# A graph layer and a sparse mixture of experts in one kernel: expert tiles of 96 rows instead of 128

### Which function is being tuned?

```python
# x: 3327 x 128, adj: 3327 x 3327 (0/1), 64 experts, 128 -> 256 -> 128, the best 2 of 64 for each token
def gnn(features, adj, Wq, Wk):
    Qn, Kn = cos_normalize(features @ Wq.T), cos_normalize(features @ Wk.T)
    att = softmax(where(adj > 0, Kn @ Qn.T, -9e15), axis=1)
    return 0.5 * (att @ features) + 0.5 * features

def ffn(x, Wr, br, W1, b1, W2, b2):
    topk_logits, topk_idx = top_k(x @ Wr + br, 2)
    gates = softmax(topk_logits, axis=1)
    combine = zeros((T, 64)).at[arange(T)[:, None], topk_idx].add(gates)
    for e in range(64):
        h = relu(x @ W1[e] + b1[e])
        out = out + combine[:, e:e + 1] * (h @ W2[e] + b2[e])
    return out

x = x + gnn(layernorm(x), adj, Wq, Wk)
x = x + ffn(layernorm(x), ...)
```

### What does the change do?

Tiles have 96 rows instead of 128, so the worst case is 132 tiles instead of 115, and the ring has 8 slots instead of 12 (16 full turns and 4 tiles, instead of 9 and 7). The table is longer than 128 entries, so its columns are computed in two halves. TensorE reads W2 in place, with the address in a register that it loads itself once per turn, and VectorE's copy of W2 is gone. A token's result goes to scratch row `p * 26 + t` instead of `t * 128 + p`, so that loading back is contiguous for each partition; the row that no token fills is written at the start from zeros instead of by a memset at the end. The padding in front of each region is 96 rows.

```diff
+TILE = 96
-CAP = NPAD + P
+CAP = NPAD + TILE
-FTILES = (2 * N_TOK + N_EXP * (P - 1)) // P
-RING = 12
+FTILES = (2 * N_TOK + N_EXP * (TILE - 1)) // TILE
+RING = 8
...
+        def load_results(eng):
+            for k in range(RING):
+                eng.wait_ge(ysc_s[k], (TURNS + (k < REST)) * 16)
+            for h, (t0, t1) in enumerate(CHUNKS):
+                for c in range(2):
+                    src = yt[c * NPAD:(c + 1) * NPAD, :].rearrange("(p t) d -> p t d", t=TILES)
+                    eng.dma_start(y_sb[c][:, t0:t1, :], src[:, t0:t1, :]).then_inc(y_in_s[h][c], 16)
...
-            sp.dma_start(xs.rearrange("(e r) d -> r e d", r=CAP)[0:P],
-                         padrow[:, None, :].to_broadcast([P, N_EXP, ROW]))\
+            sp.dma_start(xs.rearrange("(e r) d -> r e d", r=CAP)[0:TILE],
+                         padrow[0:TILE, None, :].to_broadcast([TILE, N_EXP, ROW]))\
               .then_inc(padw_s, 16)
+            for c in range(2):
+                sp.dma_start(yt[c * NPAD + N_TOK:(c + 1) * NPAD, :], padrow[0:NPAD - N_TOK, 0:D])\
+                  .then_inc(ypad_s, 16)
...
-                        sp.dma_start(xg[:, c, :], xs[ds(rows[c - c0], P), :]).then_inc(xg_s[c], 16)
+                        sp.dma_start(xg[0:TILE, c, :], xs[ds(rows[c - c0], TILE), :]).then_inc(xg_s[c], 16)
...
-                    src = yt[c * NPAD:(c + 1) * NPAD, :].rearrange("(t p) d -> p t d", p=P)
-                    sp.dma_start(y_sb[c][:, t0:whole, :], src[:, t0:whole, :]).then_inc(y_in_s[h][c], 16)
...
-            link(pool.iota(dest[:, :, :], [[NPAD, 2], [P, TILES]], base=0, channel_multiplier=1))
+            link(pool.iota(dest[:, :, :], [[NPAD, 2], [1, TILES]], base=0, channel_multiplier=TILES))
...
-                        in_=ys[:, c, :], in_offset=None, bounds_check=YT_ROWS - 1, oob_is_err=False)\
+                        in_=ys[0:TILE, c, :], in_offset=None, bounds_check=YT_ROWS - 1, oob_is_err=False)\
...
-                nc.tensor.transpose(xtp[c % 2][:, 0:P], xg[:, c, 0:D], id32[:, :]).then_inc(xtp_s, 1)
+                nc.tensor.transpose(xtp[c % 2][:, 0:TILE], xg[0:TILE, c, 0:D], id32[0:TILE, 0:TILE]).then_inc(xtp_s, 1)
...
-                    last = mm(hp[c % 2][h][:, 0:P], w1s[:, c % 2, P * h:P * h + P], xt[:, c % 2, :],
+                    last = mm(hp[c % 2][h][:, 0:TILE], w1s[:, c % 2, P * h:P * h + P], xt[:, c % 2, 0:TILE],
...
-                    last = mm(yp[c % 2][:, 0:D], ht[:, c % 2, h, :], w2s[:, c % 3, P * h:P * h + P],
+                    last = mm(yp[c % 2][0:TILE, 0:D], ht[:, c % 2, h, 0:TILE], w2_sb[:, ds(e * HID + P * h, P)],
...
             def tiles_turn(it, n):
+                experts = load_entries(pe, expert_regs, it * RING, -(-n // 4) * 4, N_EXP - 1)
                 for c in range(n):
...
-            link(V.tensor_scalar(cnti[:, :], cnt, float(P - 1), None, ALU.add))
-            link(V.tensor_scalar(nti[:, :], cnti[:, :], 7, None, ALU.arith_shift_right))
+            link(V.tensor_scalar(cnti[:, :], cnt, float(TILE - 1), 2731.0, ALU.add, ALU.mult))
+            link(V.tensor_scalar(nti[:, :], cnti[:, :], 18, None, ALU.arith_shift_right))
+            for g in range(2):
+                link(V.tensor_scalar(ind2, cin[:, :], row, None, ALU.is_gt))
+                link(V.scalar_tensor_tensor(ind, cex[:, :], row, ind2, ALU.is_le, ALU.mult))
+                link(pick(0, iota_e[:, :]))
+                link(pick(2, last_row[:, :]))
+                link(pick(3, ind))
+                V.scalar_tensor_tensor(c_(1), c_(3), sback[:, g:g + 1], c_(2), ALU.mult, ALU.add).then_inc(tv_s, 1)
...
-            def pick_w2(it, c, e):
-                if not isinstance(it, int) or it * RING + c >= 3:
-                    dve.wait_ge(yp_s, it * RING + c)
-                V.tensor_copy(w2s[:, c % 3, :], w2_sb[:, ds(e * HID, HID)]).then_inc(w2s_s, 1)
```

More of the change, by code:

```diff
@@ L124, in gnn_moe_program @@
         padx = sb("padx", [P, TILES], fp32)
-        srow = sb("srow", [P, 1], fp32)
-        sback = sb("sback", [P, 1], fp32)
+        srow = sb("srow", [P, 2], fp32)
+        sback = sb("sback", [P, 2], fp32)
         m_half = sb("m_half", [P, 4], fp32)
@@ L154, in gnn_moe_program @@
         gf = g_sb[:, :, :, :].rearrange("p a t d -> p (a t d)")
[L155 to L158, removed]
+        ntf, cin, cex, ends, last_row = (gf[:, n * N_EXP:(n + 1) * N_EXP] for n in range(5))
+        cnti, nti = (gf[:, n * N_EXP:(n + 1) * N_EXP].bitcast(i32) for n in (5, 6))
+        inds = [[p32[:, g, n * N_EXP:(n + 1) * N_EXP] for n in range(3)] for g in range(2)]
+        tv = sb("tv", [P, 2, 4], fp32)
+        table = plo[0:1, 0:2, :].rearrange("o s n -> o (s n)").bitcast(i32)
         combt = gf[0:N_EXP, 0:4 * P].rearrange("p (s u n) -> p s u n", s=2, u=2)
@@ L165, in gnn_moe_program @@
         ht = p32f[:, 6 * P + 4:10 * P + 4].rearrange("p (s h n) -> p s h n", s=2, h=2)
-        w2s = phi[:, 0:3, :].rearrange("p r n -> p (r n)").bitcast(fp32).rearrange("p (s n) -> p s n", s=3)
         rings = big[:, 5 * NPAD:]
@@ L214, in gnn_moe_program @@
         lgb_s = sem("logits_biased")
-        ypad_s = sem("y_padding_made")
+        ypad_s = sem("y_padding_written")
         stats_s = sem("stats_made")
@@ L267, in gnn_moe_program @@
         w1s_s = sem("w1_picked")
-        w2s_s = sem("w2_picked")
         hp_s = sem("hidden_made")
@@ L383, in load_turn @@
                     some = min(4, n - c0)
-                    rows = load_entries(sp, row_regs[c0:], it * RING + (P + c0), some, XS_ROWS - P)
+                    rows = load_entries(sp, row_regs[c0:], it * RING + (2 * P + c0), some, XS_ROWS - TILE)
                     for c in range(c0, c0 + some):
                         wait_scattered(sp, it, c)
-                        sp.dma_start(xg[:, c, :], xs[ds(rows[c - c0], P), :]).then_inc(xg_s[c], 16)
+                        sp.dma_start(xg[0:TILE, c, :], xs[ds(rows[c - c0], TILE), :]).then_inc(xg_s[c], 16)
             expert_tiles(sp, load_turn)
[L391 to L396, removed]
-                    src = yt[c * NPAD:(c + 1) * NPAD, :].rearrange("(t p) d -> p t d", p=P)
-                    sp.dma_start(y_sb[c][:, t0:whole, :], src[:, t0:whole, :]).then_inc(y_in_s[h][c], 16)
-                    if t1 == TILES:
-                        sp.dma_start(y_sb[c][0:112, t1 - 1, :], src[0:112, t1 - 1, :]).then_inc(y_in_s[h][c], 16)
-                        sp.dma_start(y_sb[c][112:127, t1 - 1, :], src[112:127, t1 - 1, :]).then_inc(y_in_s[h][c], 16)
+            sp.wait_ge(hp_s, FTILES + 2)
+            sp.wait_ge(w1s_s, FTILES)
+            sp.wait_ge(ypad_s, 32)
+            load_results(sp)
             for h, (t0, t1) in enumerate(CHUNKS):
@@ L447, in _ @@
                            allow_small_or_imprecise_dtypes=True))
-            link(pool.iota(dest[:, :, :], [[NPAD, 2], [P, TILES]], base=0, channel_multiplier=1))
+            link(pool.iota(dest[:, :, :], [[NPAD, 2], [1, TILES]], base=0, channel_multiplier=TILES))
             link(pool.iota(tok[:, :], [[P, TILES]], base=0, channel_multiplier=1,
                            allow_small_or_imprecise_dtypes=True))
-            link(pool.iota(srow[:, :], [[0, 1]], base=0, channel_multiplier=1,
+            link(pool.iota(srow[:, :], [[P, 2]], base=0, channel_multiplier=1,
                            allow_small_or_imprecise_dtypes=True))
             link(pool.iota(padrow[:, D:D + 1].bitcast(i32), [[0, 1]], base=NOWHERE, channel_multiplier=0))
-            link(pool.tensor_scalar(region[:, :], iota_e[:, :], float(CAP), float(P), ALU.mult, ALU.add))
+            link(pool.tensor_scalar(region[:, :], iota_e[:, :], float(CAP), float(TILE), ALU.mult, ALU.add))
             link(pool.tensor_scalar(padx[:, :], tok[:, :], float(N_TOK), float(NOWHERE), ALU.is_ge, ALU.mult))
-            pool.tensor_scalar(sback[:, :], srow[:, :], -float(P), -float(P), ALU.mult, ALU.add)\
+            pool.tensor_scalar(sback[:, :], srow[:, :], -float(TILE), -float(TILE), ALU.mult, ALU.add)\
                 .then_inc(const_s, 1)
@@ L543, in send_turn @@
                     pool.indirect_dma_start(
-                        out=yt[:, :], out_offset=bass.IndirectOffsetOnAxis(ap=xg[:, c, D:D + 1].bitcast(i32), axis=0),
-                        in_=ys[:, c, :], in_offset=None, bounds_check=YT_ROWS - 1, oob_is_err=False)\
+                        out=yt[:, :], out_offset=bass.IndirectOffsetOnAxis(ap=xg[0:TILE, c, D:D + 1].bitcast(i32), axis=0),
+                        in_=ys[0:TILE, c, :], in_offset=None, bounds_check=YT_ROWS - 1, oob_is_err=False)\
                         .then_inc(ysc_s[c], 16)
@@ L718, in _ @@
             stay_awake(*idle, 30)
[L720 to L723, removed]
+            for g in range(2):
+                pe.wait_ge(tv_s, g + 1)
+                for c in range(2):
+                    last = mm(score[1][0:1, P * (2 * c + g):P * (2 * c + g) + P], tv[:, g, c:c + 1], id32[:, :],
+                              start=True, stop=True)
+                last.then_inc(tr_s, 1)
```

(48 more changed lines are left out.)

### Where does the old version spend its time?

How to read it: one execution, slowest core, us unless ns; L and a number is a source line. 1 busy time by engine, 2 the same in 40 slices (tenths; PEclk the granted TensorE clock), 3 DMA queues, 4 the chain that set the end, 5 groups by cost and what they waited for, 6 DMA issues and landing times.

```text
span 542.5 us, 16908 instructions
## 1 busy us (share of the span) xinstructions
PE 481.6 (89%) x5307; PEld 428.1 (79%) x5307; DVE 416.3 (77%) x1167; ACT 338.1 (62%) x802; POOL 276.6 (51%) x345
## 2 busy tenths in 40 slices
PE   5764999999999999999999999978999999999970
PEld 4443799998898988889888899867888878888850
DVE  3897568888989888898888987864777666777626
ACT  3797666766656666666666657304777667777620
POOL 7896105335072451724517245162777777777740
PEclk8799799999999999999999999998999999999995
DMA  9990776564845548435263329413333333322139
GB/s 343 208 160 0 283 256 235 227 212 164 319 143 214 207 166 313 152 126 196 102 243 134 136 82 422 158 37 80 90 87 92 83 93 87 78 54 52 32 77 301
DMA packets 44555, 87.43 MB, mean 161 GB/s; under 512 B 6683, under 2 KB 36728, under 8 KB 39788
## 3 DMA queue, kind: packets, MB, share of 16 engines
q1 hardware_dynamic: 38668, 79.89, 45.9%
q0 software_dynamic: 5344, 6.91, 4.0%
q10 hardware_dynamic: 512, 0.23, 0.1%
HBM read 74.14 MB, written 16.96 MB: 168 GB/s over the span
## 4 chain that ended last, share of the span: by engine, by line
PE 40%; DVE 25%; issue 13%; POOL 10%; DMA 3%; DVEq 3%; ACT 3%; SPq 2%; POOLq 0%; ACTq 0%
PE score L623 8%; DVE plo L1009 6%; PE acc L738 4%; DVE big L948 4%; PE route L751 4%; PE score L751 4%; POOL xs L510 3%; PE acc L641 3%; PE acc L645 3%; PE score L620 3%; PE acc L643 3%; PE spare L738 3%; PE score L730 2%; POOL yt L543 2%; POOL w_sb L463 2%
## 5 line engine op out<-in xcount | busy, mean ns | idle before, releaser
L623 PE MATMUL score<-big 128*128 (+1 forms) x1014 | 159.2, 275 | 0.0
L853 ACT ACTIVATE p<-score 128x512 f32<-128x512 f32 x169 | 100.9, 597 | 77.2 <-PE score L623 60.0
L543 POOL DMA_INDIRECT yt<-big x115 | 112.6, 979 | 44.2 <-ACT big L902 26.5
L641 PE MATMUL acc<-fx,phi 128*128 128x129 f16 x676 | 124.6, 220 | 8.2 <-DVE plo L1009 8.2
L1009 DVE TENSOR_TENSOR plo<-p,phi 128x512 f16<-128x512 f32 x169 | 118.8, 709 | 13.9 <-ACT phi L854 9.7
L645 PE MATMUL acc<-fx,plo 128*128 128x129 f16 x676 | 124.8, 222 | 0.0
L643 PE MATMUL acc<-fx,phi 128*128 128x128 f16 x676 | 124.2, 219 | 0.0
L854 ACT ACTIVATE phi<-score 128x512 f16<-128x512 f32 x169 | 100.5, 595 | 0.0
L620 PE MATMUL score<-idm,big 128*128 128x128 bf16 x676 | 93.5, 220 | 0.0
L623 PEld LDWEIGHTS score<-big 128*128 128x128 f16 x1014 | 85.8, 99 | 4.1
L641 PEld LDWEIGHTS acc<-fx,phi 128*128 128x128 f16 x676 | 66.4, 98 | 20.9 <-DVE plo L1009 12.2
(11 more groups left out here) (156 smaller groups left out, 868.7 us busy)
## 6 DMA issues: line engine op xcount, KB each, us to landing
big<-adj_in SPq DMA_DIRECT2D x26, 1664.0 KB, 7.0
w_sb<-w_in SPq DMA_DIRECT2D x8, 1032.0 KB, 9.8
big<-xs SPq DMA_DIRECT2D x115, 65.0 KB, 1.8
xs<-padrow SPq DMA_DIRECT2D x1, 4160.0 KB, 31.4
big<-w_in SPq DMA_DIRECT2D x1, 3328.0 KB, 10.3
w_sb<-yt SPq DMA_DIRECT2D x4, 512.0 KB, 6.2
yt<-big POOLq DMA_INDIRECT x115, 2.2
big<-w_in SPq DMA_DIRECT2D x1, 1664.0 KB, 14.5
```

The lines of the kernel that those rows point to most:

```text
L543: pool.indirect_dma_start(out=yt[:, :], out_offset=bass.IndirectOffsetOnAxis(ap=xg[:, c, D:D + 1].bitcast(i32), axis=0), in_=ys[:, c, :], ...
L623: last = mm(o, qk[:, a, cols], qk[:, c, ds(b * 256, 256)], start=False, stop=(n == 2 and j == 1), skip_group_check=True)
L641: mm(acc[odd][:, i, 0:D + 1], phi[:, r, w], fx[:, t, D:FXC], start=(t == 0 and i == 0), stop=False, skip_group_check=True)
L853: A(p32[:, r, :], score[r][:, :], ACT.Exp)
```

### How fast was the old version?

| | before |
|---|---|
| median of 3 runs | 545.0 us |
| the profiled execution | 544.4 us |
| its span | 542.5 us |
| PE / PEld / DVE / ACT / POOL busy | 89 / 79 / 77 / 62 / 51% |
| expert tiles | about 368 to 523 us |
| results back, added, stored | about 524 to 542.5 us |

### Faster or slower?

New time over old: 1.048, so slower.

The changed kernel takes 571.1 us (571.0 to 571.5), the kernel before 545.3: ratio 1.048, interval 1.046 to 1.050. It is 26 us slower, where 3 us slower had been forecast, and the time lies above the range.

What follows compares the result with a forecast made beforehand. The prediction took the ring of 8's round trip to bound the expert tiles, at 1.18 us a tile. From 545 us it added 9 for that and took off 5 at the end: about 548 us, range 533 to 564.

Steps and rivals of the forecast that it cites:

- GpSimd's scatters set the pace before: Expert tiles, kernel before: scatter busy 0.97 us plus 0.30 us, 1.28 us for each of 115 tiles, 147 us; TensorE needs 1.0.
- A scatter of 96 rows costs something between the cost by row and the whole, about 1.1 us a tile: GpSimd in the expert tiles: 132 scatters take 145 us, between 136 us wholly by row and 169 us without shrinking.
- The ring of 8 binds: Expert tiles: a slot's round of 9.3 to 9.6 us sets 1.18 us a tile, 156 us for 132, 9 more.
- Register loads at each turn make it 8.5 to 9 us for TensorE, and the copy of W2 is off the path: TensorE, 17 turns: 8 times 0.87 plus 1.5 to 2 us each; dropping VectorE's W2 copy was given no gain.
- The end is 4 to 6 us shorter: Loading results after the scatters: pieces of 2 to 4 KB a partition issue in about half the time; 3.4 MB still moves.
- The way to a faster kernel: scatter and transfers shrink with the rows: Expert tiles: a turn takes 8.4 us, the loop 139 us, the kernel about 533 us; faster overall was given 0.42.
- the 0.87 that the prediction worked out from the number of columns: TensorE's share per tile in us, down from 1.0: transpose and hidden matmuls stream 96 columns, result ones still 128.

### Why was the prediction wrong?

The main cause of the 26 us is the number and pace of the trips through GpSimd's scatter, in two parts. Seventeen more tiles cost 20 us: with a ring of 12 the changed kernel took 560.3 us with 135 tiles and 536.4 with 115, 1.19 us a tile. The ring of 8 slots cost 14.5: with 12 slots the kernel took 560.3 us, an estimated 556.6 without three tiles that were added for it, against 571.1. All the rest of the change gives back 8: with 12 slots and 115 tiles, too few for some routings, it is that much faster than the kernel before (536.4 against 544.2), mostly because each interval from scatter to scatter is 0.06 us shorter (1.22 instead of 1.28).

The prediction's terms, 545 + 9 - 5, add up to 549 us; it says about 548.

- *GpSimd's scatters set the pace before.* Right: 1.29 us a tile over 114 intervals, against the 1.0 us that TensorE needs.
- *A scatter of 96 rows costs something between the cost by row and the whole, about 1.1 us a tile.* Mis-sized. It cost 0.92 us, 0.97 before, and 0.30 follows either: 1.22. By row it would have been 0.73. In the changed kernel part of this is hidden behind the ring, but with 12 slots it alone leaves 160 us (131 times 1.22), 12 more than before and 4 more than the 156 that the prediction gave the whole stage. The Trainium skill's page "DMA: Bandwidth & Descriptors", section "Anatomy of one DMA — SWDGE (gpsimd) path", gives a DMA issued by GpSimd a fixed cost of about 2 us, most of it until the last byte is confirmed as landed, besides the time for its bytes. This case's trace agrees: 2.33 us from the scatter's start to its landing with 96 rows of 512 B, 2.26 with 128.
- *The ring of 8 binds.* Right in kind: in the chain of waits one slot's scatter, landing, load, compute and next scatter follow each other without a gap, once in each turn. Undersized, and this is the step that failed: 1.18 us a tile was forecast, from a round of 9.3 to 9.6 us, and it took 10.57, 1.32 a tile. The sum had 3.6 us from transpose to scaled result, read inside a turn where nothing waits; the trace after has 5.5 for the slot that closes the turn. In it are 0.86 us of TensorE's own register load, and 2.7 us for two tiles' matmuls on TensorE that take 1.9 where nothing waits. From result to scatter it has another 0.8 us. Against that, 0.97 of GpSimd's work was counted twice, since the 2.3 us to landing begin when GpSimd begins. The excess over forecast is 0.14 us times 132, 18 us, of the 20 by which the stage was missed (176 us instead of 156). At the scatter's measured pace the forecast round would not have bound at all, as 8 scatters at 1.22 take 9.8 us: that the forecast had the ring as the limit came from pricing the scatter at 1.1 us, and was luck. Not all that the ring costs is this round, either: against 1.22 us a tile the steady turns lose 9.8 us, the first three turns 4.1 and the exit from the loop 2.6.
- *Register loads at each turn make it 8.5 to 9 us for TensorE, and the copy of W2 is off the path.* The price was there, but it was set beside the round trip as a rival limit and not added into it. Copying W2 on VectorE again, which takes the load off TensorE, made the changed kernel 5 to 6 us faster (565.4). Reading W2 in place was a loss with this ring.
- *The end is 4 to 6 us shorter.* Right in sign, half in size: 21.1 to 18.6 us from the last scatter, 2.5 won. Issuing fell by more than forecast, from 11.2 us to 4.0; the prediction took its first 8.6 us for the whole. But the loads still cannot begin before the last landing, and behind them the additions fill VectorE (5.79 of the 6 us from 559 to 565) while the queues are full (share of the 16 engines 1.03 at 556 to 562 us).
- *The way to a faster kernel: scatter and transfers shrink with the rows.* The scatter shrank by 5% (0.97 to 0.92 us) and the transfers did not: the medians of all, 2.2 us to the landing and 1.8 for a load, are the same in both kernels, though the single ones read went from 2.26 to 2.33 and from 1.97 to 1.77. The turn of 8.4 us that this way needed was also shorter than the 8.5 to 9 that the prediction itself gave TensorE.

The 20, 14.5 and 8 us are steps from kernel to kernel along one line, so that they add up to the 26 within 1 us says little; that the price of a tile, 1.19 us, agrees with the interval of 1.22 in the trace says more. The pause of 2.9 us on GpSimd at 544.2 us, at the exit from its loop, is in the changed kernel and, with 2.3 and 1.8 us, in the ones with 8 slots and W2 copied or 128 rows, but in none with 12 slots; what it waits for was not found, nor why one early scatter took 4.1 us to land.

### What carries over to other kernels?

When every tile ends in an operation that sets the pace and whose cost hardly depends on its size, fewer and fuller tiles win, even if they carry more padding: 25% fewer rows took 5% off the scatter here. A ring must hold its whole round trip, counted for the slot that meets the once-a-turn work, and everything that an engine does once a turn (a register load above all) belongs in that sum, not beside it. Before an engine is given something "in place", see whether it then has to load the address itself, and whether it is on the round.

### What did the runs show of the hardware?

Where a load of registers from SBUF begins matters: 8 entries from a multiple of four paused TensorE 0.86 to 0.89 us, 8 from two entries further 2.2 to 2.3; 12 entries took 1.15 and, from two entries further, 3.1 to 3.4. The Trainium skill's page "Advanced Engine Details and Errata", section "Memory Cachelines", gives SBUF lines of 16 bytes, four entries of this table. The runs agree with that, as starts at a multiple of four were fast (20 among them, which is no multiple of eight) and those two entries off slow; starts one or three off were not tried, and which part of the load pays for it is not shown. The two kernels with the long pauses also have a lower granted clock of TensorE: 0.83 of full speed from 384 to 424 us with a ring of 10 slots (574.4 us in all), and 0.74 from 440 to 520 us with 8 slots and the table shifted by two entries (617.7 us in the profiled run). The changed kernel, with pauses of 0.9 us, has 1.00 from 404 to 544 us. That the pauses are the reason was not tested. The changed kernel has a short fall earlier: TensorE was busy for 1.66 us of the 3 from 388 to 391, and from 391 to 394 us the granted clock was 0.60, most of it at the lower of its two levels, 1.2 instead of 2.4 GHz.

The 96-column matmuls were hardly cheaper either. Transposes of successive tiles, the changed kernel's timeline:

```profile
451.69 0.25 PE L735 MATMUL score<-id,big 96*128 96x96 f32 x1
...
452.66 0.25 PE L735 MATMUL score<-id,big 96*128 96x96 f32 x1
```

They are 0.97 us apart where nothing waits, 1.00 before, and not the 0.87 that the prediction worked out from the number of columns.
